# Small VectorE operands of graph convolutions held in a PSUM bank

**Trace summary.** How to read it: one execution, slowest core, us unless ns; L and a number is a source line. 1 busy time by engine, 2 the same in 40 slices (tenths; PEclk the granted TensorE clock), 3 DMA queues, 4 the chain that set the end, 5 groups by cost and what they waited for, 6 DMA issues and landing times.

```text
span 6518.4 us, 163150 instructions
## 1 busy us (share of the span) xinstructions
PE 5360.0 (82%) x44496; PEld 5147.3 (79%) x44497; DVE 5232.9 (80%) x8445; ACT 3933.0 (60%) x6663; POOL 4439.1 (68%) x4327
## 2 busy tenths in 40 slices
PE   5567887899998998888477777699979979996887
PEld 4456887899997997888476767699979979996887
DVE  8797887699995555999588888699968868887988
ACT  2253343699994444555244444399979979994554
POOL 2855773777756776774677777477667757766773
PEclk9799999999999999999778787799989989998999
DMA  1295554566665665887233333356545545555665
GB/s 52 82 336 181 157 160 149 159 211 214 213 199 153 177 179 170 246 247 237 77 104 103 103 103 103 100 169 177 166 141 171 168 133 168 169 158 161 198 192 168
DMA packets 653994, 1068.40 MB, mean 164 GB/s; under 512 B 135502, under 2 KB 136934, under 8 KB 653816
## 3 DMA queue, kind: packets, MB, share of 16 engines
q1 hardware_dynamic: 515832, 937.11, 43.0%
q0 software_dynamic: 137984, 129.13, 12.4%
HBM read 679.56 MB, written 386.18 MB: 163 GB/s over the span
## 4 chain that ended last, share of the span: by engine, by line
POOL 30%; PE 26%; issue 14%; DVE 13%; DMA 12%; ACT 4%; SPq 0%; DVEq 0%; POOLq 0%; ACTq 0%
PE pC L1691 17%; POOL ring L643 15%; POOL ring L654 12%; DMA ring<-table,src_row 10%; PE pB L1710 4%; POOL sorted_d L658 3%; ACT sel L771 3%; DMA sel_room<-sel_d 2%; PE pA L1700 2%; DVE sel_room L1447 2%; DVE z L1295 1%; DVE z L1299 1%; PE pB L1660 1%; ACT aT L817 1%; PE pD L1660 1%
## 5 line engine op out<-in xcount | busy, mean ns | idle before, releaser
L643 POOL DMA_INDIRECT ring<-table,src_row x3136 | 3188.7, 1017 | 1422.1 <-issue 827.5
L1691 PE MATMUL pC<-ring,sel 128*128 x25088 | 2989.2, 278 | 551.7 <-DMA ring<-table,src_row 287.9
L1691 PEld LDWEIGHTS pC<-ring,sel 128*128 128x128 f32 x25088 | 2889.1, 193 | 679.0 <-issue 662.3
L771 ACT CAST sel<-sel_room 128x2048 f32<-128x2048 uint8 x784 | 1482.8, 1891 | 741.3 <-DVE sel_room L1447 361.7
L1286 DVE TENSOR_TENSOR asum<-pC,own 128x512 f32<-128x512 f32 x784 | 535.7, 683 | 486.2 <-PE pC L1691 485.2
L1295 DVE TENSOR_TENSOR z<-pB,dinv 128x512 f32<-128x512 f32 x784 | 539.8, 689 | 231.7 <-PE pB L1710 220.1
L658 POOL DMA_INDIRECT sorted_d<-kept x392 | 484.0, 1235 | 235.1 <-issue 123.8
L793 ACT COPY aT<-pA 128x512 f32<-128x512 f32 x784 | 445.4, 568 | 321.0 <-PE pA L1700 320.9
L787 ACT ACTIVATE tnew<-xc,dinv 128x64 f32<-128x64 f32 x2352 | 592.1, 334 | 1.8 <-DVE xc L1351 1.6
L654 POOL DMA_INDIRECT ring<-table,src_key x392 | 383.5, 978 | 210.0 <-issue 119.2
L809 ACT ACTIVATE sq<-xc 128x512 f32<-128x512 f32 x294 | 185.4, 631 | 515.6 <-DVE xc L1333 515.5
(11 more groups left out here) (259 smaller groups left out, 7257.9 us busy)
## 6 DMA issues: line engine op xcount, KB each, us to landing
table<-tnew SPq DMA_DIRECT2D x882, 256.0 KB
own<-table SPq DMA_DIRECT2D x784, 256.0 KB
sel_room<-sel_d SPq DMA_DIRECT2D x686, 256.0 KB
xres<-xnew SPq DMA_DIRECT2D x294, 256.0 KB
xt<-xres SPq DMA_DIRECT2D x294, 256.0 KB
xt<-in_x SPq DMA_DIRECT2D x196, 256.0 KB
ring<-table,src_row POOLq DMA_INDIRECT x3136
plain<-hh SPq DMA_DIRECT2D x98, 256.0 KB, 3.7
```

The costliest lines, as they stand in the source:

```text
L643: pool.indirect_dma_start(ring[:, (b % RB) * U + j, :], None, table[k - 1], bass.IndirectOffsetOnAxis(ap=row["src"][:, b * U + j:b * U + j ...
L771: nc.scalar.copy(sel32[:, q % 2].rearrange("p k n -> p (k n)"), sel[:, q].rearrange("p k n -> p (k n)")).then_inc(s["f_sel"], 1)
L1691: ins = nc.tensor.matmul(pC[q % 2][:, j * D:j * D + width], sel32[:, q % 2, 2 * j + e, :], columns[:, bass.ds(spot[2 * j + e], width)], st ...
```

**Old kernel.**

- median of 3 runs: 6498.98 us (6487.65 to 6515.61)
- profiled execution: time, span: 6520.12 us, 6518.4 us
- PE, DVE, ACT, POOL busy: 82%, 80%, 60%, 68%
- chain that ended last: POOL 30%, PE 26%, issue 14%, DVE 13%, DMA 12%, ACT 4%
- POOL L643, the gathers of the convolutions: x3136, 3188.7 us, mean 1017 ns
- PE L1691, the sums over gathered rows: x25088, 2989.2 us
- DVE L1295, L1297, L1299, L1349, L1350, L1351, mean: 689, 693, 692, 696, 692, 692 ns

**Task.**

```python
def _L3_gnn_ref(x, edge_index, W, b, gamma, beta, num_rounds):
    n = x.shape[0]
    loops = jnp.arange(n, dtype=edge_index.dtype)
    src = jnp.concatenate([edge_index[0], loops])
    dst = jnp.concatenate([edge_index[1], loops])
    deg = jax.ops.segment_sum(jnp.ones_like(dst, dtype=x.dtype), dst, num_segments=n)
    dis = jnp.where(deg > 0, jax.lax.rsqrt(deg), 0.0)
    norm = dis[src] * dis[dst]
    for _ in range(num_rounds):                      # 4 rounds
        h = x @ W
        msgs = h[src] * norm[:, None]
        agg = jax.ops.segment_sum(msgs, dst, num_segments=n) + b
        mu = agg.mean(axis=-1, keepdims=True)
        var = agg.var(axis=-1, keepdims=True)
        x = (agg - mu) * jax.lax.rsqrt(var + EPS) * gamma + beta
    return x
...
h = jnp.maximum(_layernorm(x, axis=-1), 0.0)
x = x + _L0_gnn_ref(h, ...)     # two convolutions with relu, then a sigmoid gate
h = jnp.maximum(_layernorm(x, axis=-1), 0.0)
x = x + _L1_gnn_ref(h, ...)     # two convolutions with relu
h = jnp.maximum(_layernorm(x, axis=-1), 0.0)
x = x + _L2_gnn_ref(h, ...)     # attention over the edges
h = jnp.maximum(_layernorm(x, axis=-1), 0.0)
x = x + _L3_gnn_ref(h, ..., 4)  # four rounds of convolution and layer norm
```

**Change tried.** Two PSUM banks that no product of these stages uses (`held`; CONV_GATE uses them, and so keeps its operands in SBUF) are filled by copies at the head of CONV_A, CONV_B, CONV_RES and ROUND_A. VectorE then reads the bias, in CONV_A and CONV_B also the second factor `dinv`, and in the rounds and LAST the centred bias, gamma and beta from there; the reciprocal deviation of those four stages is written to and read from there. The products of a PSUM bank with `dinv` (L1295) still read `dinv` from SBUF. No instruction of the loops is added or removed.

```diff
--- before.py
+++ after.py
@@ -223,7 +223,10 @@
         pays = flat2(pay_in).rearrange("p (b j c) -> p b j c", b=YB, j=U)
         pay_cols = flat2(pay_in)
         iota_ps = pA[1][:, 0:P]
-        iota_made = pD[0][:, 0:P]
+        held = two_banks[3]
+        dinv_ps, iota_made, bias_ps = held[:, 0:NBLK], held[:, NBLK:NBLK + P], held[:, NBLK + P:NBLK + P + D]
+        round_ps = held[:, 512:512 + 3 * D].rearrange("p (k d) -> p k d", k=3)
+        rstd_ps = held[:, 512 + 3 * D:512 + 3 * D + S4 * GB].rearrange("p (a s) -> p a s", a=S4)
         apart = [pB[0], pB[1], pD[0], pD[1]]
         q_sb = gate[:, :, 0:U * D].rearrange("p a (j d) -> p a j d", j=U)
         qk_sb = gate[:, :, U * D:2 * U * D].rearrange("p a (j d) -> p a j d", j=U)
@@ -231,7 +234,7 @@
         NAMES = ("srow_in grow g_out h_ready h_used cnt_in tot_ready base_done hT_made eq_done m_ready p_done r_used pos_ready sorted_out sorted_in srt_f srt_t "
                  "a_tr a_ev a_qkv a_q a_att a_exp a_pay a_sel a_sum a_z a_c "
                  "row_in c1 c2 oht_ready oht_used flag_ready fast_wt "
-                 "f_sel f_agg f_add f_trans f_evac f_mm f_z f_sqin f_sq f_var f_std f_pre f_x f_out "
+                 "held_in f_sel f_agg f_add f_trans f_evac f_mm f_z f_sqin f_sq f_var f_std f_pre f_x f_out "
                  "f_cat f_gtr f_gev f_gmm f_gin f_gate chz chx chn sel_made dst_done late_done go const_in iota mask oh_ready oh_used deg_done root_done norm_done zero_ready zero_out zero_pay  "
                  "chain dchain sq_ready std_ready "
                  "trans_done aT_ready y_ready cat_ready catT_psum catT_ready g_ready gate_ready "
@@ -1270,6 +1273,20 @@
                       "chx": lambda k: NG * sum(X_LINKS.get(j, 0) for j in range(k)),
                       "chn": lambda k: NG * sum(N_LINKS.get(j, 0) for j in range(k))}
 
+            def rvec(j):
+                return round_ps[:, j, :].unsqueeze(1).to_broadcast([P, GB, D])
+
+            def hold(k):
+
+                copies = {CONV_A: [(dinv_ps[:, 0:512], dinv[:, 0:512]), (dinv_ps[:, 512:NBLK], dinv[:, 512:NBLK]), (bias_ps, bsb[:, BIAS[CONV_A], :])],
+                          CONV_B: [(dinv_ps[:, 0:512], dinv[:, 0:512]), (dinv_ps[:, 512:NBLK], dinv[:, 512:NBLK]), (bias_ps, bsb[:, BIAS[CONV_B], :])],
+                          CONV_RES: [(bias_ps, bsb[:, BIAS[CONV_RES], :])],
+                          ROUND_A: [(round_ps[:, 0, :], bcent[:]), (round_ps[:, 1, :], bsb[:, B_GAMMA, :]), (round_ps[:, 2, :], bsb[:, B_BETA, :])]}
+                for to, a in copies.get(k, []):
+                    nc.vector.tensor_copy(to, a).then_inc(s["held_in"], 1)
+                if k in copies:
+                    dve.wait_ge(s["held_in"], sum(len(c) for j, c in copies.items() if j <= k))
+
             def fast(k, n, u, it):
 
                 live, m, q, turn = at(n, u, it, x_part(k) + 1)
@@ -1294,12 +1311,13 @@
                         after(dve, "f_sq", k, m, S4)
                     link(nc.vector.tensor_tensor(zt, b3(y_bank(k, q)[:]), col(dinv, m), ALU.mult))
                     if k in ROUNDS:
-                        nc.vector.tensor_tensor(zt, zt, bcent[:].unsqueeze(1).to_broadcast([P, GB, D]), ALU.add).then_inc(s["f_z"], 1)
+                        nc.vector.tensor_tensor(zt, zt, rvec(0), ALU.add).then_inc(s["f_z"], 1)
                     else:
-                        link(nc.vector.tensor_tensor(zt, zt, vec(BIAS[k]), ALU.add))
+                        b = vec(BIAS[k]) if k == CONV_GATE else bias_ps.unsqueeze(1).to_broadcast([P, GB, D])
+                        link(nc.vector.tensor_tensor(zt, zt, b, ALU.add))
                     if k in (CONV_A, CONV_B):
                         landed(dve, st_t, T_STORES, k, m, q, turn, lag=S4)
-                        nc.vector.scalar_tensor_tensor(b3(tnew[:, q, :]), zt, 0.0, col(dinv, m), ALU.max, ALU.mult).then_inc(s["f_out"], 1)
+                        nc.vector.scalar_tensor_tensor(b3(tnew[:, q, :]), zt, 0.0, col(dinv_ps, m), ALU.max, ALU.mult).then_inc(s["f_out"], 1)
                     if k == CONV_GATE:
                         after(dve, "f_gtr", k, m, S4)
                         landed(dve, t0_in, T0_LOADS, k, m, q, turn)
@@ -1335,7 +1353,7 @@
                 live, m, q, turn = at(n, u, it, x_part(k) + 1)
                 if live and k in LN_RELU + ROUNDS:
                     link = linker("chn", k, m, N_LINKS[k])
-                    r = rstd[:, q, :]
+                    r = rstd_ps[:, q, :] if k in ROUNDS else rstd[:, q, :]
                     after(dve, "f_std", k, m)
                     link(nc.vector.reciprocal(r, std[:, q, :]))
                     if k in LN_RELU:
@@ -1347,8 +1365,8 @@
                         if k != LAST:
                             after(dve, "f_out", k, m, S4)
                         link(nc.vector.tensor_tensor(b3(xc[:, q, :]), b3(z[:, q, :]), spread(r), ALU.mult))
-                        link(nc.vector.tensor_tensor(b3(xc[:, q, :]), b3(xc[:, q, :]), vec(B_GAMMA), ALU.mult))
-                        ins = nc.vector.tensor_tensor(b3(xc[:, q, :]), b3(xc[:, q, :]), vec(B_BETA), ALU.add)
+                        link(nc.vector.tensor_tensor(b3(xc[:, q, :]), b3(xc[:, q, :]), rvec(1), ALU.mult))
+                        ins = nc.vector.tensor_tensor(b3(xc[:, q, :]), b3(xc[:, q, :]), rvec(2), ALU.add)
                         if k == LAST:
                             link(ins)
                             landed(dve, x_in, X_LOADS, k, m, q, turn)
@@ -1469,6 +1487,7 @@
                             dve.wait_ge(s["fast_wt"], 2)
                             for n in (-2, -1):
                                 select(n, n, 0)
+                        hold(k)
                         steps(dve, k, enter if k == FIRST else build if k == CONV_A else fast)
             with dve.Else():
               histogram()
```

**After the run.** Change in run time: -0.74%.

| | before | after |
|---|---|---|
| median | 6508.94 us (6 runs, 6487.65 to 6530.27) | 6458.53 us (6 runs, 6456.02 to 6464.1) |
| ratio, 95% interval | | 0.9926, 0.9908 to 0.9945 |
| span of the profiled execution | 6518.4 us | 6456.9 us |
| gathers of the convolutions, mean | 1017 ns | 966 ns |

The kernel is 0.7% faster, 50 us by the medians; 102 us were forecast.

The account below looks back on a forecast made before the run. GpSimd's gather issue was taken to bound rounds two and three, the last stage and first convolution, with TensorE next. Savings of 59, 31, 12 and about 3 us, less 3 for copies, made 102: 6400 us, range 6365 to 6445.

Parts of the forecast that it names:

- The mechanism: Convolution gathers: a VectorE instruction with two SBUF operands keeps GpSimd waiting to its end; one with a PSUM operand does not.
- The step that failed: Periods read from gather counts: last stage 5.48 us a group, first convolution 5.33, both called bounded by GpSimd.
- The forecast 12 us of the first convolution: First convolution: some 0.12 us a group saved over 98 groups by faster gathers, 12 us.
- the 31 us of the last stage: Last stage: 0.32 us a group saved over 98 groups as its gathers are no longer held, 31 us.
- the rounds' term: Rounds two and three: 5.44 us a group falls to TensorE's about 5.14, 0.30 us each over 98 groups, 59 us.
- nothing gained in the third convolution: Third convolution: near TensorE's bound already (98% busy, 5.04 us a group); among other stages saving about 3 us together.
- the rival of a slower VectorE: Small operands come slower from PSUM, VectorE passes 5.5 us a group and bounds; about 6540 us; slower given 0.02.
- The 3 us for the copies at the heads of four stages: Stage heads: the copies that fill the PSUM banks cost about 3 us.

**Why the prediction was right in direction and too large.**

The main cause of the gain: a VectorE instruction that reads two tensors from SBUF holds up GpSimd's issue of a gather until it ends, and in three of eight convolution stages, the rounds before the last, that issue was what bounded the kernel. The first of them stood at 5.23 us a group, close to the next bound of 5.19, so the gain came in the second and third. With an operand in PSUM the hold is gone. The second and third round went from 523.7 and 525.8 us to 503.4 and 504.1, 42 of the 61 us between the two profiled executions (50 us by the medians). With the change in the four rounds alone the kernel took 6457.0 us, against 6458.5 us with all of it; with the change in the other convolutions alone it took 6521 us, against 6505 of the kernel before beside it.

**The mechanism was right, though inferred from two gathers.** The prediction read that a VectorE instruction with two SBUF operands keeps a gather waiting to its end, and one with an operand in PSUM does not. All 3136 gathers bear it out. Take what VectorE is doing 0.11 us after a gather begins: before, some 1140 met a pair of SBUF operands and lost 230 us together; some 720 met an instruction with one operand in PSUM and lost 2.7 us, none over 0.06 us. After, 1670 met one with an operand in PSUM, and again none lost over 0.06 us. In the 856 gathers of over 1.0 us before, the remainder of VectorE's instruction less the time lost is 0.12 us in the median (0.12 to 0.13 from the 10th to the 90th percentile). The pair must have begun first. Before, 833 gathers began at least 0.06 us into such an instruction with at least 0.19 us of it to go, and all 833 lost over 0.06 us; in 80 cases the two began within 0.04 us of each other, and in 82 VectorE began 0.05 to 0.11 us after the gather, and none of these gathers did. In the 80 it was VectorE's instruction that was lengthened, to 0.72 us in the median and 0.76 at most, in place of 0.69. The Trainium skill, page "SBUF — State Buffer", section "SBUF: two separate sides", describes this as an exclusive lock on a port pair that VectorE and GpSimd share, taken also by a VectorE instruction with two SBUF inputs, that one only against a GpSimd operation that reads SBUF (the gather's row numbers lie there), and held for the whole instruction by whichever starts first. The traces agree on the condition and on the order, with the counts above. They do not show "for the whole instruction" on GpSimd's side: where the gather was not the one held, VectorE's instruction grew by 0.07 us at most, and the gather took 0.94.

**The step that failed: the pace of a stage was taken from GpSimd's rate of issue.** The prediction divided the number of gathers in 200 us by four and called 5.33 us a group the period of the first convolution and 5.48 that of the last stage, "all by GpSimd". In those two stages GpSimd runs up to 11 or 12 groups ahead of the sums, so that is its own rate while the ring has room, not the stage's. The stages' real periods were 5.89 and 6.02 us. TensorE's instruction counts of the same stretches said so: in the first convolution 1482 instructions, at 44 a group, make 33.7 groups summed in 200 us, 5.94 us each, against 37.5 gathered. The forecast 12 us of the first convolution came out as a loss of 3.4 us, seen in all four further kernels that keep dinv in PSUM there (574.2 to 574.5 us) and not in the one that does not (571.0). Of the 31 us of the last stage 8.8 were seen, and even those are not shown to be the change's: with the rounds and the last stage as before, it took 572.5 us, and with the change, in one of them without gamma and beta, 568.3 to 575.3 in four kernels. VectorE's instructions limit it: with one of its nine left out it took 21 to 28 us less, where the 0.69 us of that one are 68 us over the stage, so another bound lies close behind. These two terms are 43 of the 102 us. (By the prediction's own periods they would be 19 and 33 us, not 12 and 31.)

**The size of the rounds' term.** 59 us were forecast for the second and third round, 42 came. The period before was 5.40 and 5.42 us, not the 5.44 of one stretch of 200 us. The period after is 5.19 to 5.20, not 5.14: the bound was taken from a convolution whose ScalarE is half idle, while in the rounds ScalarE is 96% busy. With ScalarE's eight products a group replaced by one copy the rounds fell to 5.13 to 5.15 us.

**What else was right:** nothing gained in the third convolution, where TensorE was 98% busy, though its gathers lost 16 us together before and 1 us after; small operands do not come more slowly out of PSUM (687 ns in place of 692), so the rival of a slower VectorE did not arise. The 3 us for the copies at the heads of four stages were not seen: from the last own-row add of the stage ahead to the first of the third convolution it took 72.4 us before and 71.8 after, to the first of the fourth 33.5 and 33.4, to the first of the first round (with the attention stage between) 1110.2 and 1109.7.

**What remains open.** The second convolution, which ends in the gate, was 5.8 us shorter though its instructions are the same; in the other kernels it took 773.3 to 781.1 us, so this is the scatter of one execution. The three rounds with SBUF operands scatter more: in two profiled kernels they took 507.3 and 509.1 us where 117 and 118 of 392 gathers took over 1.0 us, 523.7 to 525.8 where 136 to 139 did, and 528.8 where 148 did. So the time of a round follows the number of gathers held; what makes that number fall one way or the other in an execution is open. The kernel before spread over 6483 to 6535 us in 19 runs beside the experiments, the changed one over 6456 to 6464 in 6, and the one with the change in the rounds alone over 6455 to 6475 in 7. That fits, but no single execution was traced at either end of the spread. Which of the ring of waits in the first convolution could be shortened, and what bounds the last stage after VectorE, was not tried either.

**What to carry to other kernels.**

Where one engine runs ahead of the others through a deep buffer, count groups at the consumer, not at the producer, before calling the producer the bound: if it does more groups per microsecond than are consumed, as in the first convolution and the last stage here, making it faster gives nothing. Where GpSimd's indirect DMAs do set the pace, VectorE instructions with two SBUF tensors are the first suspects, and it is enough to move so many of their small operands to PSUM that GpSimd gets ahead (two of four here: with gamma and beta left in SBUF the kernel took 6462.1 us against 6458.5). For the bound that comes next, take a stage with the same work on every engine, not the fastest one.

**What the runs showed of the hardware.**

- A gather's issue takes 0.94 us alone. A VectorE instruction with two SBUF tensors that began at least 0.06 us before it holds it: the loss is what was left of that instruction, less 0.12 us. Begun within 0.04 us of the gather, it held none of 80.
- An instruction with a PSUM operand as either input held none of some 2390 gathers in the two profiles for over 0.06 us, and 6 of 7021 in the five others, by 0.08 us at most; one with a single tensor (a reduction, a reciprocal) held 7 of some 1070 in the two profiles.
- A broadcast second operand of 128 x 64 or 128 x 8 in PSUM makes an instruction of 128 x 512 fp32 take 687 ns, in SBUF 692 to 696. A reciprocal of 128 x 8 written to PSUM takes 203 ns, to SBUF 195.
- The second product by dinv of CONV_A waited longer with dinv in PSUM: over the whole stage VectorE was idle for 15.6 us before it, against 7.8 us with dinv in SBUF. Its waits for TensorE's products fell by 5.2 us and those for the sums rose by 1.7, its instructions took 1 us less, and the stage lost 3.4 us. Why it waits was not tried.
